# Two attentions with 8-wide heads, each as one list of 40 units

## What was changed

All units of an attention become one list of 40, in which scores run three units ahead across the border of two batches. The maxima of the next batch stand in units 0 to 5, two steps in each, the shift in unit 6 (with its copy by ScalarE in unit 8). A batch's output is turned, now in bank 7, in unit 0 of the next and projected in unit 1. One normalization is moved ahead of the list, and matmuls into a spare bank (`pe_keep_clock`) are added around the first maxima and the first shift.

```diff
--- before.py
+++ after.py
@@ -214,7 +214,7 @@
 
 
 
-        NORM_ORDER = [(2, 0), (2, 1), (2, 2), (3, 0), (2, 3), (3, 1), (3, 2), (3, 3)]
+        NORM_ORDER = [(2, 0), (2, 1), (2, 2), (2, 3), (3, 0), (3, 1), (3, 2), (3, 3)]
 
         def turn_of(i, b):
             return 2 * B + NORM_ORDER.index((i, b)) if i in (2, 3) else B * i + b
@@ -703,20 +703,21 @@
 
 
         MAX_STEPS = {8: (0, 1), 9: (2, 3), 10: (4, 5), 11: (6, 7), 12: (8,), 13: (9,), 14: (10,), 15: (11,)}
-        MAX_DENSE = {0: (0,), 1: (1,), 2: (2, 3), 3: (4, 5), 4: (6, 7), 5: (8, 9), 6: (10, 11)}
-        MAX_LATE = {4: (0, 1), 5: (2, 3, 4), 6: (5, 6, 7), 7: (8, 9), 8: (10, 11)}
 
         def norm_slots(l, b):
 
-            m = norms(2 * l, b)
-            out_ = {}
-            for mm in m:
-                out_[0 if mm["i"] == 2 or b == 0 else 2 if l == 2 else 3] = mm
-            return out_
+            if l == 2:
+                return {2: norm_of(5, b - 1)} if b else {}
+            late = {2 if b > 1 else 3: norm_of(3, b - 1)} if b else {}
+            return {0: norm_of(2, b + 2), **late} if b < 2 else late
+
+        def norm_ahead(l):
+
+            return norm_of(2, 1) if l == 1 else norm_of(4, B - 1)
 
         def dense_steps(l, b, t):
 
-            return () if b == B - 1 else (MAX_LATE if l == 1 else MAX_DENSE).get(t, ())
+            return (2 * t, 2 * t + 1) if b < B - 1 and t < 6 else ()
 
         def pe_max(pe, l, b, j):
 
@@ -803,17 +804,13 @@
         def pe_dense(pe, l):
 
             s = L[l]
-            pe.wait_ge(R["ve"], VB_[l] + B)
-            pe.wait_ge(R["vm"], l + 1)
-            pe.wait_ge(m1["cp"], 16 * (l + 6))
-            if l == 1:
-                pe.wait_ge(m1["md"], 16)
+            U = B * NT
 
             def shift(b):
                 pe_shift(pe, s, b)
 
-            def scores(b, t):
-                n = b * NT + t
+            def scores(n):
+                b, t = divmod(n, NT)
                 w, off = SEGS[t][0:2]
                 if t == 0:
                     pe.wait_ge(Z["nmT"], s["zb"] + b + 1)
@@ -832,12 +829,14 @@
                     last = nc.tensor.matmul(o, idP[:, off:off + w], mpart[2], start=False, stop=True)
                 last.then_inc(s["sT"], 1)
 
-            def values(b, t):
-                n = b * NT + t
+            def values(n):
+                b, t = divmod(n, NT)
                 w, _, h0, h1, at = SEGS[t]
                 pe.wait_ge(s["pl"], n + 1)
                 vh, vl_ = [v[0:w, b, at:at + h1 - h0, :].rearrange("p s d -> p (s d)") for v in (VBh, VBl)]
                 for q in range(QT):
+                    if t == 0 and b and q % 2 == 0:
+                        pe.wait_ge(s["on"], 2 * (b - 1) + q // 2 + 1)
                     o = bank(5 + q // 2, 9 * (h1 - h0), off=144 * (q % 2) + 9 * h0)
                     ph, pl = Ph[n % 3][0:w, 128 * q:128 * q + 128], Pl[n % 3][0:w, 128 * q:128 * q + 128]
                     nc.tensor.matmul(o, ph, vh, start=t == 0 and q % 2 == 0, stop=False, skip_group_check=True)
@@ -847,44 +846,61 @@
 
             def turn(b):
                 pe.wait_ge(s["on"], 2 * b + 2)
+                pe.wait_ge(N["xt"], turned[0])
+                if b:
+                    pe.wait_ge(done, B * 2 * l + b)
                 for q in range(QT):
-                    last = nc.tensor.transpose(bank(0, 128, off=128 * q), attn[:, q, 0:128], identf[:])
+                    last = nc.tensor.transpose(bank(7, 128, off=128 * q), attn[:, q, 0:128], identf[:])
                 last.then_inc(Z["atp"], 1)
 
             def project(b):
-                pe.wait_ge(N["xt"], turned[0])
                 pe_out_chunk(pe, s, b, 0, 1, f"wo{l}")
 
+            pe.wait_ge(R["ml"], HB[l] + NH[l])
+            for j in range(12):
+                pe_max(pe, l, 0, j)
+                if l == 2:
+                    pe_keep_clock(pe, 1, spare=3)
+                if l == 1 and j == 9:
+                    pe_norm(pe, norm_ahead(l))
+            pe.wait_ge(R["ve"], VB_[l] + B)
+            pe.wait_ge(R["vm"], l + 1)
+            pe.wait_ge(m1["cp"], 16 * (l + 6))
+            if l == 1:
+                pe.wait_ge(m1["md"], 16)
+            pe_keep_clock(pe, 4, spare=3)
             shift(0)
-            for t in range(3):
-                scores(0, t)
-            for b in range(B):
+            pe_keep_clock(pe, 2, spare=3)
+            for n in range(3):
+                scores(n)
+            if l == 2:
+                pe_norm(pe, norm_ahead(l))
+            for n in range(U):
+                b, t = divmod(n, NT)
                 m = norm_slots(l, b)
-                if b:
+                if t == 7:
+                    values(n)
+                if n + 3 < U:
+                    scores(n + 3)
+                if t != 7:
+                    values(n)
+                if t == 0 and b:
                     turn(b - 1)
-                for t in range(NT):
-                    if t + 3 < NT:
-                        scores(b, t + 3)
-                    values(b, t)
-                    if t == 0 and b:
-                        project(b - 1)
-                    for j in dense_steps(l, b, t):
-                        pe_max(pe, l, b + 1, j)
-                    for at in (2, 4):
-                        if t - at in m and (at == 2) == (t - at < 1):
-                            if at == 2 and b:
-                                pe.wait_ge(s["res"], b)
-                            pe_norm(pe, m[t - at])
-                    if t == (NT - 1 if l == 1 else NT - 2) and b < B - 1:
-                        shift(b + 1)
-                    if l == 2 and b == B - 1 and t == NT - 2:
-                        pe_router(pe, 2, 0)
-                if b < B - 1:
-                    for t in range(3):
-                        scores(b + 1, t)
-            turn(B - 1)
+                if t == 1 and b:
+                    project(b - 1)
+                for j in dense_steps(l, b, t):
+                    pe_max(pe, l, b + 1, j)
+                if t - 3 in m:
+                    if b:
+                        pe.wait_ge(done, B * 2 * l + b)
+                    pe_norm(pe, m[t - 3])
+                if t == 6 and b < B - 1:
+                    shift(b + 1)
+                if l == 2 and b == B - 1 and t == NT - 2:
+                    pe_router(pe, 2, 0)
             if l == 2:
                 pe.wait_ge(F[2]["c"], 1)
+            turn(B - 1)
             project(B - 1)
 
         def act_dense(act, l):
@@ -892,7 +908,9 @@
 
             def copy_out(b):
                 act.wait_ge(Z["atp"], s["cb"] + b + 1)
-                nc.scalar.activation(aT[:, 0, :], bank(0), ACT.Copy).then_inc(Z["at"], 1)
+                nc.scalar.activation(aT[:, 0, :], bank(7), ACT.Copy).then_inc(Z["at"], 1)
+            if l == 1:
+                act_norm(act, norm_ahead(l))
             act_shift(act, s, 0)
             for b in range(B):
                 m = norm_slots(l, b)
@@ -901,13 +919,14 @@
                     w = SEGS[t][0]
                     act.wait_ge(s["sT"], n + 1)
                     act_exp(act, s, 0, n, w, src=bank(2 + n % 3, S, w))
+                    if n == 2 and l == 2:
+                        act_norm(act, norm_ahead(l))
                     if t == 2 and b:
                         copy_out(b - 1)
-                    for at in (3, 5):
-                        if t - at in m and (at == 3) == (t - at < 1):
-                            act_norm(act, m[t - at])
-                if b < B - 1:
-                    act_shift(act, s, b + 1)
+                    if t - 5 in m:
+                        act_norm(act, m[t - 5])
+                    if t == 8 and b < B - 1:
+                        act_shift(act, s, b + 1)
             if l == 2:
                 act_exp_logits(act, 2, 0)
             copy_out(B - 1)
@@ -918,21 +937,29 @@
             def residual(b):
                 dve.wait_ge(Z["op"], s["cb"] + b + 1)
                 dve_res(dve, l, s, b)
+            for j in range(12):
+                if l == 1 and j == 3:
+                    dve_stats(dve, norm_ahead(l))
+                if l == 1 and j == 7:
+                    dve_scale(dve, norm_ahead(l))
+                dve_max(dve, l, 0, j)
+            dve_shift(dve, s, 0, 16, 12)
+            if l == 2:
+                dve_norm(dve, norm_ahead(l))
             for b in range(B):
                 m = norm_slots(l, b)
                 for t in range(NT):
+                    if t in m:
+                        dve_stats(dve, m[t])
+                    if t == 6 and b < B - 1:
+                        dve_shift(dve, s, b + 1, 16, 12)
                     for j in dense_steps(l, b, t):
                         dve_max(dve, l, b + 1, j)
-                    if t in m:
-                        dve_stats(dve, m[t])
-                    for at in (1, 2):
-                        if t - at in m and (at == 1) == (t - at < 1):
-                            dve_scale(dve, m[t - at])
+                    if t - 2 in m:
```

(27 more changed lines are left out.)

## The program it belongs to

```python
x: (4, 512, 128), ctx: (4, 77, 128)
...
# the second of the four layers (the first attention with 8-wide heads)
def _L1_xattn_ref(q, k, v, mask, Wq, bq, Wk, bk, Wv, bv, Wo, bo):
    B, S, D, H = (4, 256, 128, 16)
    HD = D // H
    ...
    logits = jnp.einsum('bhqd,bhkd->bhqk', qh, kh) / jnp.sqrt(jnp.float32(HD))
    logits = logits + mask * -1000000000.0
    weights = jax.nn.softmax(logits, axis=-1)
    attn = jnp.einsum('bhqk,bhkd->bhqd', weights, vh)
    attn = attn.transpose(0, 2, 1, 3).reshape(q.shape[0], -1, D)
    return attn @ Wo.T + bo
...
# the third (the second attention with 8-wide heads)
def _L2_xattn_ref(q_in, kv_in, Wq, Wk, Wv, Wo):
    ...
    w = jnp.einsum('bqhd,bthd->bhqt', q, k) * scale
    w = jax.nn.softmax(w.astype(jnp.float32), axis=-1).astype(q.dtype)
    out = jnp.einsum('bhqt,bthd->bqhd', w, v).reshape(B, Q, D)
    return out @ Wo.T
...
    x = x + _L0_xattn_ref(...)
    x = x + _L0_ffn_ref(_layernorm(x, axis=-1), ...)
    x = x + _L1_xattn_ref(_layernorm(x, axis=-1), ctx_1024, ctx_1024, mask_1x1xSxS2_fk1, ...)
    x = x + _L1_ffn_ref(_layernorm(x, axis=-1), ...)
    x = x + _L2_xattn_ref(_layernorm(x, axis=-1), ctx_1024, ...)
    x = x + _L2_ffn_ref(_layernorm(x, axis=-1), ...)
    x = x + _L3_xattn_ref(_layernorm(x, axis=-1), ctx_1024, ...)
    x = x + _L3_ffn_ref(_layernorm(x, axis=-1), ...)
```

## The kernel as it stood

| | us |
|---|---|
| median of 3 runs | 1358.07 (1355.01 to 1358.21) |
| the profiled execution's own time | 1356.85 |
| its span in the trace | 1355.1 |
| TensorE busy | 1112.7 (82%) |
| VectorE busy | 865.5 (64%) |
| ScalarE busy | 743.6 (55%) |
| GpSimd busy | 687.3 (51%) |

### Its profile

How to read it: one execution, slowest core, us unless ns; L and a number is a source line. 1 busy time by engine, 2 the same in 40 slices (tenths; PEclk the granted TensorE clock), 3 DMA queues, 4 the chain that set the end, 5 groups by cost and what they waited for, 6 DMA issues and landing times.

```text
span 1355.1 us, 26290 instructions
## 1 busy us (share of the span) xinstructions
PE 1112.7 (82%) x10126; PEld 694.9 (51%) x10126; DVE 865.5 (64%) x2193; ACT 743.6 (55%) x1501; POOL 687.3 (51%) x688
## 2 busy tenths in 40 slices
PE   4578989989996998987899867768888878888766
PEld 2235555655654554544556534445555446656666
DVE  3667667777446974554678744558878855564498
ACT  2256656756773624344566345446776645455355
POOL 2145665655784514445477645524455545364266
PEclk9599999999997999998999988879998979899888
DMA  4000000001002100000000000010000000000000
GB/s 158 1 1 22 27 16 17 17 16 33 17 17 37 41 1 1 1 1 1 14 1 2 2 1 0 2 31 1 1 1 1 1 1 1 1 1 1 2 9 25
DMA packets 9351, 17.79 MB, mean 13 GB/s; under 512 B 5004, under 2 KB 5730, under 8 KB 8892
## 3 DMA queue, kind: packets, MB, share of 16 engines
q1 hardware_dynamic: 9228, 16.12, 4.1%
HBM read 14.52 MB, written 1.05 MB: 11 GB/s over the span
## 4 chain that ended last, share of the span: by engine, by line
PE 55%; DVE 23%; POOL 10%; ACT 6%; issue 5%; SPq 1%; DMA 0%; POOLq 0%; DVEq 0%; ACTq 0%
POOL P L1024 4%; DVE xn L267 4%; PE ps L988 3%; DVE mx L746 3%; PE ps L309 3%; PE ps L2066 3%; PE ps L2055 2%; DVE mx L1182 2%; PE ps L2056 2%; PE ps L2057 2%; POOL rstd L283 2%; PE ps L1173 2%; PE ps L1244 2%; PE ps L1247 2%; PE ps L1246 2%
## 5 line engine op out<-in xcount | busy, mean ns | idle before, releaser
L1024 POOL TENSOR_TENSOR P<-P 128x512 bf16<-128x512 f32 (+1 forms) x304 | 353.3, 1177 | 309.3 <-ACT P L1009 308.0
L1006 ACT ACTIVATE P<-ps 128x512 bf16<-128x512 f32 (+1 forms) x272 | 161.9, 595 | 96.4 <-PE ps L1247 31.7
L1009 ACT ACTIVATE P<-ps 128x512 f32<-128x512 f32 (+1 forms) x272 | 161.8, 595 | 32.6 <-POOL P L1024 32.6
L1182 DVE TENSOR_REDUCE mx<-ps 128x1 f32<-128x589 f32 x128 | 96.9, 767 | 77.5 <-PE ps L1176 75.8
L746 DVE TENSOR_REDUCE mx<-ps 128x6 f32<-128x462 f32 x144 | 80.1, 581 | 74.2 <-PE ps L732 40.4
L267 DVE TENSOR_SCALAR xn<-x,mv,rstd 128x128 f32<-128x128 f32 x128 | 75.0, 647 | 32.2 <-POOL rstd L283 32.2
L2265 POOL TENSOR_SCALAR work<-work 128x512 f32<-128x512 f32 x36 | 35.0, 971 | 97.1 <-DVE work L2223 97.1
L1932 POOL TENSOR_TENSOR work<-work 128x512 bf16<-128x512 f32 x48 | 55.7, 1161 | 44.5 <-ACT work L1905 44.3
L2303 PE MATMUL ps<-fh,xh 128*128 128x128 bf16 x256 | 50.2, 235 | 15.8 <-DVE x L2432 12.8
L1173 PE MATMUL ps<-work,xh 128*128 128x512 bf16 x128 | 52.0, 410 | 12.2 <-DVE mx L1182 11.2
L2146 ACT ACTIVATE work<-ps,cols 128x512 f32<-128x512 f32 x72 | 47.3, 688 | 22.8 <-PE ps L2057 22.5
(11 more groups left out here) (445 smaller groups left out, 3926.1 us busy)
## 6 DMA issues: line engine op xcount, KB each, us to landing
work<-in_fw SPq DMA_DIRECT2D x12, 503.0 KB, 3.4
pw<-in_pw SPq DMA_DIRECT2D x1, 2240.0 KB, 9.4
attn<-in_selB SPq DMA_DIRECT2D x4, 308.0 KB, 3.9
x<-in_x SPq DMA_DIRECT2D x1, 1024.0 KB, 4.9
attn<-in_g SPq DMA_DIRECT2D x1, 1024.0 KB
out_x<-x SPq DMA_DIRECT2D x4, 256.0 KB, 2.0
attn<-in_g SPq DMA_DIRECT2D x1, 512.0 KB
V<-in_selA SPq DMA_DIRECT2D x1, 308.0 KB, 3.0
```

Of the source, the lines that this page charges most:

```text
L1006: nc.scalar.activation(Ph[n % 3][0:rows, :], src, ACT.Exp, **kw)
L1009: nc.scalar.activation(Pf[n % 2][0:rows, :], src, ACT.Exp, **kw).then_inc(s["ex"], 1)
L1024: nc.gpsimd.tensor_tensor(Pl[n % 3][0:rows, :], Pf[n % 2][0:rows, :], Ph[n % 3][0:rows, :], ALU.subtract).then_inc(s["pl"], 1)
L1182: nc.vector.tensor_reduce(mx[:, q, h:h + 1], ps[:, p:p + 512 + KC], AX, ALU.max).then_inc(L[0]["mx"], 1)
```

## A guess before measuring

The first attention was taken as nearly bound by TensorE, the second by waits. Gains of 12 and 16.5 us, 28.5 us, less 2.5 us of costs gave 26 us: 1358 becomes 1332 us, range 1317 to 1350.

## On the chip

The edit saved 2.4% of the run time.

| | before | after |
|---|---|---|
| median, us | 1358.01 | 1325.18 (1322.49 to 1327.29) |
| ratio to before | | 0.9762, 95% interval 0.9739 to 0.9785 |
| profiled execution's own time, us | 1356.85 | 1324.52 |
| its span, us | 1355.1 | 1322.7 |

The kernel became 32.8 us faster. The lines of the page of after that matter: busy time by engine, and the groups of the exponentials' low part (L1054), the second exponential (L1039), the maxima (L747) and the normalization's scaling (L267), each with its idle time before it at the end.

The account below looks back on a forecast made before the run.

Parts of the forecast that it names:

- the three borders of the first attention: Borders between first-attention batches: the chain runs beside units 7 to 9 and scores start earlier, winning 4 us each, 12 us.
- 2.5 us of costs: Charge for one normalization moving into the first attention's first maxima on VectorE, part coming back in batch 0, plus 24 filler matmuls.
- TensorE's idle time, 4.6 us a batch: First attention, nearly bound by TensorE: the same matmuls remain, so only this idle time and a little clock can be won.
- 4.8 us of border: Second attention, bound by waits: ScalarE's gap between two batches, 833.64 to 838.43, taken as won at each of three borders.
- 0.7 us of inner waits: Second attention: waits inside a batch, added to the 4.8 us border to make 5.5 us at three borders, 16.5 us.
- a little: First attention: the part of the clock that could be won beside TensorE's idle time; no separate size given.
- The rival that would have made it slower: In-order VectorE stretches 80 units by 0.45 us each: 36 us lost against 26 won, 1368 us; chance of slower 0.07.

## Afterwards

### Why the prediction was right, and which terms were mis-sized

The prediction was 1332 us with a range of 1317 to 1350; 1325.18 us were measured, a gain of 32.8 us where 26 us were forecast.

**The main cause is that the scores of a batch's first three units now run before the last values of the batch before.** With those scores alone held back at the six borders, and everything else of the change in place, the kernel took 1346.71 us: 21.5 of the 32.8 us. With the shift put back at the end of the batch as well it took 1347.38 us, no difference beyond the intervals, so no price of the early shift by itself shows; it permits the crossing. The prediction named this mechanism. Its size was forecast too large, 12 us for the three borders of the first attention and 14.4 us for those of the second, 26.4 us together. In the traces of both runs the two attentions' stretches with the borders put back are 20.1 us longer.

**First attention, forecast 4 us at each of three borders, 12 us, less 2.5 us of costs.** The sum held: 9.5 us forecast, 10.1 us measured. With the whole border put back it took 142.9 us against 130.8 us, so the border gave 12.1 us; against the 140.9 us of before that leaves 2.0 us of cost (the 2.5 us were meant for both attentions). TensorE's idle time, 4.6 us a batch, was taken as the bound; batches 0 to 2 lost 4.2, 4.0 and 5.7 us. In batch 2 TensorE's busy time fell too, from 29.6 of 34.3 us to 27.5 of 28.6 us, and it holds one normalization fewer, so idle time alone was not a bound there. The cost was placed wrongly: the start, with the normalization among the first maxima, grew by only 0.5 us, and the last batch by 3.2 us (23.1 to 26.3 us; 26.5 us with the whole border put back). In that batch the copy of a normalization on ScalarE stands one unit earlier than before and waits 2.69 us for TensorE's turn, where it waited 1.26 us; no run moved it alone, so the cause of the 3.2 us stays open.

**Second attention, forecast 4.8 us of border and 0.7 us of inner waits, 5.5 us three times. This is the step that was mis-sized, in both terms and in opposite directions.** 16.5 us were forecast and 24.6 us came. The border was forecast at 14.4 us; with the whole border put back the four batches took 93.3 us against 85.3 us, so it gave 8.0 us (10.7 us by the run with the scores alone held back). The inner waits were forecast at 2.1 us in all, and what else the change does here was worth far more:

- Before the change rstd (a short step of GpSimd for a normalization) stood one unit earlier and VectorE's statistics, which it needs, stood later in their unit, so GpSimd waited and the low parts behind it with it. With these two steps and TensorE's turn of the normalization put back in their units and nothing else, GpSimd stood 3.71 us ahead of rstd (1.77 us with the change, 4.08 us before), batches 1 to 3 grew by 2.6, 3.3 and 1.2 us, 7.1 us together, and the kernel took 1330.65 us, 5.5 us more. Which of the three steps carries how much is not shown. The stall could be read on the page of before, where the second exponential waited 32.6 us for GpSimd (17.2 us in the page of after). The Trainium skill (TensorE: Matmul & The Clock Gate, "Architectural detail: the array is 16× 32×32, not 1× 128×128") says that GpSimd's queue is strictly first in, first out, for each of its cores. This trace agrees: the low parts behind rstd waited out the 3.71 us.
- The normalization of batch 3 left batch 0, which the prediction did not count. Put back there, batch 0 took 20.4 us instead of 16.4 us. The kernel's time, 1324.95 us, didn't move, because other stretches without a changed instruction were shorter in that kernel.
- The fillers were worth 4.1 us here, 1.6 us at the start and most of the rest in batch 0, and not a cost.

Put back one at a time these four pieces come to 23.2 of the 24.6 us. So the mechanism was right and the total came out near by errors that partly offset each other: too much for the border, too little for everything else. That part was luck.

**The clock, of which the prediction took "a little".** In the second attention the granted clock rose from 0.81 to 0.89 in batches 0 to 2 to 1.00 (a mean between the levels of 1.2 and 2.4 GHz), and TensorE's busy time for the same matmuls fell from 19.6 to 16.8 us a batch in batches 1 and 2. Fillers alone don't account for it: without any filler the clock was 0.99 and 1.00 in batches 1 and 2; with the fillers but the scores held back at the borders it was 0.84 and 0.92; with crossing scores but the normalization's steps put back, 0.93 and 0.89. So it followed the waits within and between the batches. The Trainium skill (TensorE: Matmul & The Clock Gate, "HAM oscillation — how this bites in real kernels") describes this give and take, matmuls in bursts with waits between them falling back to half clock; the 0.84 and the 1.00 agree. This was part of what a border costs, and so of the 21.5 us; no run separates the two.

**The fillers, charged together with the normalization at 2.5 us.** No cost of theirs shows. Without them the kernel took 1326.98 us, 1.8 us more, a difference within the intervals. The fillers alone in the kernel before made it 1346.94 us, 10 us faster, of which neither the prediction nor the expectation had more than 3 us. Where they stand they gave 4.2 us in the changed kernel and 6.6 us in the kernel before; the rest of the difference between 1.8 and 10 us lies in code that no edit touches, and is not shown to be theirs.

**Not foreseen: 3.9 us more behind the second attention.** In the change's trace all that follows took 465.9 us, in that of before 462.0 us. The code is the same. What differs is the clock in the last attention. Its first two batches with the change (stretch, its us, busy us of TensorE, its weight loads, VectorE, ScalarE and GpSimd, then the clock):

```profile
1060.30:1107.20 46.90, 39.91 (x372) 28.72 (x371) 22.43 (x73) 25.14 (x44) 21.53 (x21) 0.88 0.01 1
1107.20:1152.90 45.70, 39.51 (x377) 29.13 (x376) 23.37 (x65) 23.68 (x44) 20.43 (x19) 0.89 0.00 1
```

and with the change but without fillers, where the whole stretch took 462.0 us:

```profile
1062.90:1107.80 44.90, 38.24 (x372) 27.13 (x372) 21.58 (x73) 25.11 (x45) 21.55 (x21) 0.92 0.00 1
1107.80:1151.70 43.90, 37.82 (x372) 28.13 (x372) 22.95 (x65) 23.46 (x44) 20.35 (x19) 0.92 0.00 1
```

The same batches take 46.9 and 45.7 us at 0.88 and 0.89, and 44.9 and 43.9 us at 0.92. The second trace is of an execution 3.9 us below its kernel's median. Whether the change lengthens this stretch or executions differ by that much anyway, one trace of each kernel doesn't show; it stays open.

**The rival that would have made it slower**, all 80 units stretched by 0.45 us because maxima, scaling and residual stand in the same early units on VectorE, didn't come about: VectorE was busy 12.5 us of a batch of 20.5 us in the second attention, and the maxima's idle time over the kernel fell from 74.2 to 48.4 us.

### What to carry to other kernels

When batches of a software pipeline (here units whose scores, exponentials and values overlap) end in a chain that drains it, first ask what must be early (here the shift, from maxima in units 0 to 5) for the next batch's first stage to be issued before this one's last; the early chain showed no gain alone, the crossing 21.5 us. Look at the clock behind a border too when you price its gap. Look within the batch for an engine that waits for a short step of another with its own work behind it: three steps of a normalization, moved by a unit or less, were worth 2.6 and 3.3 us a batch here. And account for a change of a few us stretch by stretch: moves of 4 us in their own stretch ended as 0 and 1.8 us in the whole time, in which unchanged code differed by as much.

### What the runs showed of the hardware

Stretches with the same instructions took different times in the traces of the eight kernels. Behind the changed code they took 458.4, 461.9, 462.0, 462.0, 462.4, 464.7, 464.8 and 465.9 us, with a granted clock that differed batch by batch (0.88 against 0.92). Ahead of it, where every instruction that had run was the same, they took 496.7 to 502.3 us: in the three longest (501.2, 501.2 and 502.3 us) the granted clock over the first 100 us was 0.83, in the next four (498.0 to 500.6 us) 0.86, in the shortest 0.90. So unchanged code differs by some us from one execution to the next even where no edited instruction has run, and the differences behind the changed code are not shown to come from the edits. A difference of that size in a whole time needs the account stretch by stretch beside it.
